# A four-layer graph network on one core: comparison tables in PSUM, norms by moments, guard codes by one scan

**Trace summary.** The page is one execution under the profiler, slowest core; times in us unless marked ns, Lnnn a source line. Parts: engine busy times, 40 slices in busy tenths (PEclk is TensorE's granted clock), DMA queues, the critical chain, the costliest instruction groups (busy, mean ns, idle before and its releaser), DMA issues. The chain is left out here.

```text
span 11234.5 us, 117003 instructions
## 1 busy us (share of the span) xinstructions
PE 6368.0 (57%) x29794; PEld 4741.0 (42%) x29794; DVE 6881.3 (61%) x15872; ACT 2684.8 (24%) x8838; POOL 7822.4 (70%) x7375
## 2 busy tenths in 40 slices
PE   8733366666666664555555554666666624444443
PEld 2122245555555453444444443555555523333333
DVE  7777766666666664777777765666666663333333
ACT  0022211111111110444444431555555500000000
POOL 0088877777777772777777763777777737777776
PEclk6555588888888886777777767999999955555555
DMA  2000022222222222322323232444444432222224
GB/s 82 8 12 9 9 64 62 63 64 63 63 62 65 63 61 34 50 52 52 52 52 52 52 40 68 112 112 111 111 111 111 112 49 61 61 61 61 61 60 63
DMA packets 1361572, 704.34 MB, mean 63 GB/s; under 512 B 1171236, under 2 KB 1211912, under 8 KB 1360152
## 3 DMA queue, kind: packets, MB, share of 16 engines
q0 software_dynamic: 267936, 604.23, 20.5%
q1 hardware_dynamic: 1092984, 92.78, 7.7%
HBM read 592.56 MB, written 103.90 MB: 62 GB/s over the span
## 5 line engine op out<-in xcount | busy, mean ns | idle before, releaser
L778 POOL DMA_INDIRECT l_rows<-h_tab,l_index x1616 | 1879.6, 1163 | 506.7 <-issue 460.6
L1001 POOL DMA_INDIRECT l_rows<-h_tab,l_index x1616 | 1602.3, 992 | 550.2 <-issue 528.8
L495 POOL DMA_INDIRECT l_rows<-h_tab,l_words x1616 | 1536.7, 951 | 631.4 <-issue 427.2
L1396 POOL DMA_INDIRECT l_kv<-kv_tab,l_words x1616 | 1573.0, 973 | 503.1 <-issue 464.9
L537 PE MATMUL l_sums<-l_rows,l_onehot 128*128 128x128 f32 x3232 | 826.7, 437 | 1338.5 <-issue 1165.4
L537 PEld LDWEIGHTS l_sums<-l_rows,l_onehot 128*128 128x128 f32 x3232 | 719.4, 327 | 1445.9 <-issue 1393.8
L1129 PE MATMUL l_sums<-l_msg,l_onehot 128*128 128x256 f32 x3232 | 1216.2, 542 | 116.9 <-DVE acc L1063 76.7
L525 DVE TENSOR_TENSOR acc<-acc,l_sums 128x128 f32 x1616 | 465.0, 288 | 1328.5 <-PE l_sums L537 1122.7
L1015 ACT ACTIVATE l_msg<-l_rows,l_weights 128x128 f32<-128x128 f32 x3232 | 987.9, 388 | 1206.1 <-DMA l_rows<-h_tab,l_index 1124.0
L678 POOL DMA_INDIRECT dealt_dst<-dst_out,dst_rows x391 | 705.0, 1803 | 683.0 <-ACT dst_rows L671 590.4
L836 DVE TENSOR_TENSOR acc<-acc,l_sums 128x129 f32 x1616 | 467.7, 289 | 1149.1 <-PE l_sums L850 943.5
(11 more groups left out here) (302 smaller groups left out, 11261.5 us busy)
## 6 DMA issues: line engine op xcount, KB each, us to landing
l_rows<-h_tab,l_index POOLq DMA_INDIRECT x3232
l_words<-dealt_src SPq DMA_DIRECT2D x808, 38.0 KB, 2.0
l_kv<-kv_tab,l_words POOLq DMA_INDIRECT x1616
l_rows<-h_tab,l_words POOLq DMA_INDIRECT x1616, 2.5
dealt_src<-h SPq DMA_DIRECT2D x4, 3136.0 KB, 25.1
l_attr<-in_edge_attr SPq DMA_DIRECT2D x44, 272.0 KB, 4.5
h_tab<-h SPq DMA_DIRECT2D x3, 3136.0 KB, 12.5
kv_tab<-acc SPq DMA_DIRECT2D x7, 896.0 KB, 4.1
```

The lines of the kernel that those rows point to most:

```text
L495: pool.indirect_dma_start(rows[b][:, j, 0:D], None, table, bass.IndirectOffsetOnAxis(ap=words[b][:, j, 0:1], axis=0)).then_inc(rows_ready[ ...
L778: pool.indirect_dma_start(rows[b][:, j, 0:D], None, table, bass.IndirectOffsetOnAxis(ap=index[q // Q16 % 3][:, q % Q16 * H + j, :], axis=0 ...
L1001: pool.indirect_dma_start(rows[b][:, j, :], None, h_tab, bass.IndirectOffsetOnAxis(ap=index[q // Q16 % 3][:, q % Q16 * H + j, :], axis=0)) ...
L1396: pool.indirect_dma_start(kv[s][:, e, :], None, kv_tab, bass.IndirectOffsetOnAxis(ap=words[s][:, e, 0:1], axis=0)).then_inc(kv_ready[b], 16)
```

**Timings so far.**

| what | us |
|---|---|
| median of three runs | 11234.75 |
| lowest and highest | 11233.6, 11238.23 |
| the profiled execution | 11236.17 |
| its span | 11234.5 |
| POOL busy in it | 7822.4 |
| VectorE busy | 6881.3 |
| TensorE busy | 6368.0 |
| ScalarE busy | 2684.8 |

**Computes.**

```python
def _layernorm(x, axis=-1, eps=1e-05):
    m = jnp.mean(x, axis=axis, keepdims=True)
    v = jnp.var(x, axis=axis, keepdims=True)
    return (x - m) / jnp.sqrt(v + eps)
...
h = jnp.maximum(_layernorm(x, axis=-1), 0.0)
x = x + _L0_gnn_ref(h, ...)   # mean of h[src] over each dst, two matrices
h = jnp.maximum(_layernorm(x, axis=-1), 0.0)
x = x + _L1_gnn_ref(h, ...)   # per dst, two sums of h[src] weighted by coeff[type], matrices
h = jnp.maximum(_layernorm(x, axis=-1), 0.0)
x = x + _L2_gnn_ref(h, ...)   # attention with 4 heads, grouped by src
h = jnp.maximum(_layernorm(x, axis=-1), 0.0)
x = x + _L3_gnn_ref(h, src, dst)   # per src, the sum of h[dst]
...
# in the attention:
alpha = jnp.einsum('ehc,ehc->eh', q[row], k_j) / math.sqrt(C)
m = jnp.zeros((n, H), alpha.dtype).at[row].set(alpha)
ex = jnp.exp(alpha - m[row])
```

**Patch.**

1. *Comparisons.* Each phase copies the iota table to a PSUM bank once, and the comparisons read it there: the one-hots of the sums, all of a dealer's frames, and in the relation stage also the table of coefficients. A dealer's `in_slot` is kept in the same bank, in one copy instead of two, and is made after the four comparisons. The banks come from elsewhere: a dealer's moves have one bank instead of two, the last sum three banks of sums instead of four.
2. *Weights and row numbers* are made two blocks of 16 tiles ahead, with rings of four instead of three; the attributes of the deals by source are loaded five quads later.
3. *Guard codes.* Each tile's code is stored in its own column of `tmp`. At the end one scan along 1616 columns takes the running maximum within each block (it starts anew where the block number changes, `cont`), and 49 copies take the value at the last tile of each block. The sort works out those tiles by one more matmul; TensorE spreads the block numbers over the partitions.
4. *Norms.* 49 `bn_stats` give the moments of even and odd columns, six small instructions make mean and variance, 49 `tensor_scalar` subtract and multiply, ScalarE rectifies in seven pieces, and each piece is stored at once.
5. *Last sum.* Words are loaded for 16 tiles at once instead of four, and three words of each edge instead of all.

```diff
+def norm_vector(nc, dve, chain, moments, stat, src, tmp, var_ready, root_ready, centred):
...
+    for b in range(NB):
+        last = nc.vector.bn_stats(moments[:, b, :], src[:, b, :])
...
+    nc.vector.tensor_tensor(stat[:, 0, :], part(1), part(4), ALU.add)
...
+    chain.link(nc.vector.scalar_tensor_tensor(stat[:, 2, :], stat[:, 1, :], D / 4.0, stat[:, 1, :], ALU.mult, ALU.mult))
+    nc.vector.tensor_tensor(stat[:, 2, :], stat[:, 2, :], stat[:, 3, :], ALU.add).then_inc(var_ready, 1)
...
     dve.wait_ge(root_ready, 1)
     chain.link(nc.vector.reciprocal(stat[:, 1, :], stat[:, 3, :]))
...
+    for b in range(NB):
+        last = nc.vector.tensor_scalar(tmp[:, b, :], src[:, b, :], stat[:, 0, b:b + 1], stat[:, 1, b:b + 1], ALU.subtract, ALU.mult)
+        if b % LB == LB - 1:
+            last.then_inc(centred, 1)
...
+    for r in range(NB // LB):
+        act.wait_ge(centred, r + 1)
+        nc.scalar.activation(dst[:, r * LB:(r + 1) * LB, :], tmp[:, r * LB:(r + 1) * LB, :], ACT.Relu).then_inc(ready, 1)
...
+    for r in range(NB // LB):
+        sp.wait_ge(ready, r + 1)
+        sp.dma_start(rows[r], h[:, r * LB:(r + 1) * LB, :]).then_inc(stored, 16)
+    sp.wait_ge(stored, 16 * (NB // LB))
...
 def one_hot(nc, dve_out, place, places, tiles):
-    return nc.vector.tensor_tensor(dve_out, place[:].unsqueeze(1).to_broadcast([P, tiles, P]),
+    return nc.vector.tensor_tensor(dve_out, place.unsqueeze(1).to_broadcast([P, tiles, P]),
...
+                    if k >= 3:
+                        sp.wait_ge(summed, pairs_of((k - 2) * Q16 - 1))
+                    sp.dma_start(words[k % 3][:], blocks[k][:, :, 0:3]).then_inc(words_ready[k % 3], 16)
...
+                    one_hot(nc, onehot[q % RING][:], iota[:], words[k % 3][:].bitcast(F32)[:, at:at + H, 2:3], H).then_inc(oh_ready, 1)
...
+                nc.vector.tensor_copy(iota[:], place[:]).then_inc(laid, 1)
+                dve.wait_ge(laid, 1)
...
+        self.iota = table[:, 0:P]
+        self.in_slot = table[:, P:P + GB * GC * K].rearrange("p (c k) -> p c k", k=K)
...
+    def lay(self, dve):
+        self.nc.vector.tensor_copy(self.iota, self.place[:]).then_inc(self.laid, 1)
+        dve.wait_ge(self.laid, 1)
...
+        iota = self.iota[0:BINS, :].unsqueeze(1).to_broadcast([BINS, n, P])
...
+        dve.wait_ge(self.spread, lo // self.span)
+        nc.vector.tensor_tensor(self.in_slot[:, 0:n * GC, :], self.iota[:, 0:K].unsqueeze(1).to_broadcast([P, n * GC, K]),
+                                self.slot[:, cols].unsqueeze(2).to_broadcast([P, n * GC, K]), ALU.is_equal).then_inc(self.parted, 1)
...
+        nc.vector.tensor_tensor(self.onehot[b][:, 0:n, :], self.iota.unsqueeze(1).to_broadcast([P, n, P]),
...
+        in_slot = self.in_slot[:, at:at + n, :]
...
-            nc.tensor.matmul(self.moves[b][:, 0:P], self.left[k][:, i, :], self.next[k][:, i, :], start=True, stop=True).then_inc(self.moved, 1)
+            if g:
+                pe.wait_ge(self.move_kept, g)
+            nc.tensor.matmul(self.moves[:, 0:P], self.left[k][:, i, :], self.next[k][:, i, :], start=True, stop=True).then_inc(self.moved, 1)
...
-                    if q % ATTR == 3 and q // ATTR + 1 < DEALS // ATTR:
+                    if q % ATTR == 8 and q // ATTR + 1 < DEALS // ATTR:
                         attributes(q // ATTR + 1)
...
-                    if q % Q16 == 0 and q + Q16 < QUADS:
-                        row_numbers(q // Q16 + 1)
+                    if q % Q16 == 0 and q + 2 * Q16 < QUADS:
+                        row_numbers(q // Q16 + 2)
...
+                    nc.vector.tensor_tensor(is_rel[:], iota[:, 0:RELS].unsqueeze(1).to_broadcast([P, T16, RELS]),
...
+                                            coeff_of.unsqueeze(1).to_broadcast([P, T16, BASES, RELS]),
...
-                    own_links.link(nc.vector.tensor_tensor(found[:], found[:], mark[:], ALU.add))
-                    for half in range(2):
-                        blocks = blocks_of(nc, ENGINE.DVE, blk_src, r * T4 + half * G, G)
-                        for j in range(G):
-                            dve.wait_ge(kept, r * T4 + half * G + j + 1)
-                            c = code[:, bass.ds(blocks[j], 1), :]
-                            nc.vector.tensor_tensor(c, c, found[:, half * G + j:half * G + j + 1, :], ALU.max).then_inc(kept, 1)
...
-                nc.vector.memset(code[:], 0.0).then_inc(kept, 1)
+                    nc.vector.tensor_tensor(codes[:, r * T4:(r + 1) * T4, :], found[:], mark[:], ALU.add).then_inc(kept, 1)
...
+                nc.vector.memset(ones[:], 1.0)
+                nc.vector.tensor_copy(blk_f, blk_src[:]).then_inc(blk_ready, 1)
...
+                nc.vector.tensor_copy(table[:, 2 * P:2 * P + RELS * BASES], coeff[:].rearrange("p r b -> p (r b)"))
+                nc.vector.tensor_copy(iota, place[:])
+                nc.vector.tensor_copy(iota_s, minus[:]).then_inc(laid, 1)
+                dve.wait_ge(laid, 1)
                 prepare(0)
+                prepare(1)
...
+                dve.wait_ge(spread_out, 1)
+                for c in range(4):
+                    last = nc.vector.tensor_copy(numbers[:, c * (TILES // 4):(c + 1) * (TILES // 4)], spread[c])
+                ch.link(last)
+                nc.vector.memset(cont[:, 0:1, :], 0.0)
+                ch.link(nc.vector.tensor_tensor(cont[:, 1:, :], numbers[:, 1:].unsqueeze(2), numbers[:, 0:TILES - 1].unsqueeze(2), ALU.is_equal))
+                dve.nop(nofuse=True).then_inc(read_out, 1)
...
-                    if q % Q16 == 0 and q + Q16 < QUADS:
-                        prepare(q // Q16 + 1)
+                    if q % Q16 == 0 and q + 2 * Q16 < QUADS:
+                        prepare(q // Q16 + 2)
...
-                dve.wait_ge(kept, TILES + 1)
+                dve.wait_ge(kept, QUADS // RING)
+                ch.link(nc.vector.tensor_tensor_scan(largest.rearrange("p t a -> p (t a)"), cont.rearrange("p t a -> p (t a)"),
+                                                     codes.rearrange("p t a -> p (t a)"), 0.0, ALU.mult, ALU.max))
+                for first in range(0, NB, G):
+                    n = min(G, NB - first)
+                    ends = blocks_of(nc, ENGINE.DVE, ends_src, first, n, TILES)
+                    for j in range(n):
+                        last = nc.vector.tensor_copy(code[:, first + j:first + j + 1, :], largest[:, bass.ds(ends[j], 1), :])
+                ch.link(last)
```

235 lines of the change are left out of this document (122 added, 113 removed).

**Effect.** The edit saved 6.9% of the run time.

The changed kernel takes 10465.1 us (median of eight runs, 10457.5 to 10471.3), against 11237.7 for the kernel before in runs alternating with it: a ratio of 0.9308, with a 95% interval of 0.9298 to 0.9318. The prediction was 10480, within 10395 to 10680. The profiled execution spans 10460.8 us, 773.7 less than before.

A forecast was written before the change was run, and what follows sets the result against it. POOL's indirect DMA issues, stretched by VectorE, were taken to bound the kernel, except deals by destination, where POOL was not full. -185 - 370 - 104 - 15 - 82 + 1 = -755; 11236.2 - 755 - 1.4 = 10480, range 10395 to 10680.

The forecast's parts named there:

- Two SBUF inputs: Gathering stages: a POOL issue beginning while VectorE reads two SBUF inputs is held; one PSUM input frees it.
- Waits until that instruction ends: POOL issues: one beginning under a two-SBUF-input VectorE instruction is held until that instruction ends, 1.46 us instead of 0.95.
- the 0.1 that was charged: Deals by destination: the closed frame waits for in_slot, 0.1 us a batch for the order and a PSUM write.
- VectorE was as much the bound: Relation stage: a 16-tile block takes VectorE 21.4 us against POOL's 20.0; without the maxima VectorE needs 15.2.
- With weights two blocks ahead the index comes a block early, so POOL waits for it no more: Relation stage: earlier weights end POOL's index wait, part of a 120 us gain; net -104 us.
- Issues at 951 ns are near their floor: Last sum: issues have little left to gain; the stage was forecast at -15 us, bounds 0 and -24.
- A few waits for words: Last sum: loading words by 16 tiles instead of four removes a few waits, giving the stage's -15 us.
- The bounds of -110 and -20: Four norms: best and worst totals if the new instructions take 0.14 or 0.40 us each; forecast -82.
- its likeliest case: Whole kernel: forecast 10480, 84 in 100, from 10400 (norms best, no residue) to 10610 (residue, norms, PSUM bad).
- TensorE did not take over: Rival, 10 in 100: TensorE at a lower clock bounds the sum with deals, giving back 235 us: 10715.
- comparisons of 512 columns from PSUM kept their length: Rival, 2 in 100: PSUM comparisons are slower in both dealing phases; at 1.6 times the batch, 11530 us.
- the port is not freed: Rival, 4 in 100: POOL stays held despite the PSUM copy; norms, guard codes and words leave -131: 11105.

The follow-up runs named there:

- both probes: Two runs of the changed kernel, seven kinds of extra VectorE instruction each, one per last-sum quad; in 48 quads f32 products cost about 24 us, f32 copies about 10.
- the first probe: Changed kernel plus one VectorE instruction per last-sum quad, seven kinds by stretch; in 48 quads the SBUF f32 product cost 23.6 us, with one PSUM input 0.6.
- the kernel with all three edits: Changed kernel plus attention exponentials in PSUM, no closed frame, and pads reading rows 1 to 128: 10336.9 us, ratio 0.9194 to the kernel before.
- the square above: Relation stage, guard codes in loop or one scan: comparisons in SBUF 2184.8 (before) or 2160.4 us, in PSUM 2155.4 or 2075.6 (changed kernel).
- The first experiment: Changed kernel with all comparisons and the dealers' in_slot table back in SBUF: 11163.3 us, ratio 0.995 to the kernel before.

**Why the prediction was right, and where it was not.**

*The bound and the price of an issue.* Right: POOL's pace set the gathering stages, and with 945 ns and 0.30 us they are where the sum put them (relation: 1526.3 + 507.5 - 16.2 = 2018 us of POOL, forecast 2020; sum with deals: 1536.1 + 506.7 + 386.5 + 119.2 - 14.4 = 2534, forecast 2538 with its residue). By the profiles the five rows of the table gave 766 us for a forecast of 756; the 9 us of the first layer's matrices came on top by chance.

*The mechanism* was half stated. "Two SBUF inputs" is one of two kinds; a single input read at the quick pace (0.70 us for 1024 columns) holds POOL too (both probes). No term of the sum rested on it, since the copies and norms of the change stand where POOL gathers nothing. "Waits until that instruction ends" was too narrow as well: under instructions without a gap between them the hold can go on. In the deals by destination, before, 95 of 391 issues took 4 us or more, and nearly all the others about 1.0, which makes the mean of 1803 ns:

```profile
796.26 0.68 DVE L606 TENSOR_TENSOR dst_next<-place,first_dst 64x512 bf16<-64x512 f32 x1
796.28 4.04 POOL L678 DMA_INDIRECT dealt_dst<-dst_out,dst_rows  x1 [0.30 <-issue]
796.86 0.41 DVE L608 TENSOR_TENSOR dst_closed<-dst_begun,dst_beyond 64x512 bf16<-64x512 bf16 x1
797.19 2.28 DVE L616 TENSOR_TENSOR dst_onehot<-place,chunk_dst 128x2048 bf16<-128x2048 f32 x1
```

This issue begins in L606 and ends only 0.85 us after L616, two instructions later. In the sum with deals one gather was held so for 4.59 us, at 1417.41. And the prediction's last reading, that a running issue does not hold VectorE, is true by the first probe (8709.10) but did not follow from the earlier trace rows: line 1481 has an input in PSUM, and at 7322.19 no issue ran, as the next began at 7322.24.

*Deals by destination.* Right to 4 us. VectorE became the bound, and a batch takes 6.51 us, as `in_slot` shows:

```profile
572.03 0.42 DVE L648 TENSOR_TENSOR dst_table<-dst_table,slot_dst 128x256 f32<-128x256 f32 x1
572.48 0.42 DVE L651 TENSOR_TENSOR dst_closed<-dst_begun,dst_beyond 64x512 bf16<-64x512 bf16 x1
...
578.54 0.42 DVE L648 TENSOR_TENSOR dst_table<-dst_table,slot_dst 128x256 f32<-128x256 f32 x1
```

From `in_slot` to `closed` it is 0.45 us, where an instruction of that size that waits for nothing was followed after 0.34 (573.04 to 573.38 before): the 0.1 that was charged. It is the price of the order alone and not of a write to PSUM: in the kernel with all three edits `in_slot` still goes to PSUM and is followed after 0.33 us (602.97 to 603.30). `closed` does not read `in_slot`; it waits because the semaphore that tells of its two inputs counts `in_slot` too. A comparison of 512 columns begins 0.60 us after the last, as before. The Trainium skill's 120 cycles for a PSUM source against 58 (VectorE: DVE Perf Modes, The TRN2 errata), which the prediction weighed and would have cost 45 us, do not show in this pace.

*Relation stage.* Forecast -104, found -109, and the claim that VectorE was as much the bound stood the test of the square above. The scan and its copies:

```profile
5934.62 3.52 DVE L1163 TENSOR_TENSOR_SCAN tmp<-tmp 128x1616 f32<-128x1616 f32 x1
5938.91 1.04 DVE L1169 COPY guard_code<-tmp 128x1 f32 x8 [0.77 <-DVE tmp L1163]
...
5949.01 0.19 DVE L1173 CAST l_part<-guard_code 128x49 int32<-128x49 f32 x1
```

14.4 us less the last block's 6.2 is +8, for +10. From the first gather to the end of the last the stage lost 121.4 us (2139.9 to 2018.5) for the forecast's 116; ahead of the first gather it gained 2.8 for 2.4. But the step "With weights two blocks ahead the index comes a block early, so POOL waits for it no more" failed in its cause: the 46 us of idle time above are gone, but one block ahead does as well (+1.2 us). What ended them is that the maxima no longer stand ahead of the row numbers.

*Last sum.* The size was near (-15 for -10.8), the cause wrong. "Issues at 951 ns are near their floor" missed that 8 ns of 1616 issues are 12 us: 8 in some thirty issues that were held, 4 in the first gather alone. "A few waits for words" were 6.7 us, all ahead of the last two quads. They are gone, and the gathers as a whole take 18.7 us less (2035.5 to 2016.8), but the time behind the last issue grew from 11.3 to 18.1 us. It falls to 4.9 where the pads read different rows, so what the waits had hidden was the slow end of gathers of one row.

*Norms.* The total is right, 82.6 for 82, from terms that were off and cancel, which is luck:

```profile
514.57 9.57 DVE L74 BATCH_NORM_STATS2 moments<-x 128x6 f32<-128x128 f32 x49
...
526.19 12.65 DVE L86 TENSOR_SCALAR tmp<-x,stat 128x128 f32<-128x128 f32 x49
```

A statistic takes 0.195 us from start to start, as estimated, a subtract-multiply 0.26 instead of 0.20, +3 us a norm; behind the last piece 4.4 us remain where 5 were kept, and the small instructions took 2.0 instead of 3.5. The bounds of -110 and -20 are not what the prediction's own pitches give, about -106 and -4; nor do the terms that it names for the ends of its likeliest case, 10400 and 10610, add up to these (10431 and 10624). The result did not hang on them.

*The rivals.* TensorE did not take over: its granted clock rose from 0.83 to 0.87 in the sum with deals and its busy time fell from 1956 to 1832 us. The port was freed, and comparisons of 512 columns from PSUM kept their length, 0.68 us. The first experiment is nearly the kernel of the rival "the port is not freed", priced at 11105; it took 11163.

*What stays open.* The first gather of the last sum took 5.03 us before and 0.94 after. It began in a memset with two-input one-hots right behind it, though a memset alone holds nothing; with comparisons back in SBUF, but the copy of the table between memset and one-hots, it took 0.94 too. No run took this apart, nor why one issue is held through a chain and another is not (the one at 794.96, before, begins in L603 with L604 right behind it and takes 1.01), nor the 10 us by which the attention stage moves from kernel to kernel.

**What to carry to other kernels.**

When an engine's instruction of fixed work has several mean durations in one trace, list what the neighbour engine runs while it begins: a bound can sit on operands of another engine. Where POOL's indirect DMAs set the pace, as in these sums, keep VectorE's second operand in PSUM, even at the price of an extra copy or an extra instruction elsewhere, and mind quick copies as well as two-input products. A stage that two engines bound at once gives little to either fix alone, and only the stage's own time, not the total, tells which of several edits paid.

**What was not expected of the hardware.**

- A single-input copy of SBUF at 0.70 us for 1024 columns holds the start of an indirect DMA like a product of two inputs, by 0.21 us a quad; a memset at 0.91 us, a sum at 1.21 and a copy from PSUM at 1.22 do not.
- A hold can go on through instructions that follow each other without a gap: an issue that begins in one of 0.68 us took 4.04, to 0.85 us after the third.
- An issue of POOL that is already running does not lengthen a product of two SBUF inputs that begins in it: 38 of 48 such products began so, and all took 1.21 to 1.23 us.
- Gathers in which all 128 partitions read one row of memory keep the DMA engines 90% busy at 38 GB/s, where reads of different rows need 19% at 49 GB/s. Other rows in the pads took 10, 14 and 14 us off three stages.
